# Edge filters of an image tower: full-precision products against split products in the round format

## The edit

The grey image is split into a high part in the round format (`gray_h`, written by ScalarE) and the rest (`gray_l`, written by VectorE), and so are the band matrices, once, at the start. Each of the three full-precision products of a filter becomes three products in the round format: high by high, low weights by high, high weights by low. The halo rows are stored three times, at partitions 0, 32 and 64 (high, high, low), and one product over 70 partitions takes them against edge weights stored in the same places (the high part at 0 and 64, the low part at 32). It is still six DMAs, each now of three shifted rows at once. Both slots share one grey image in three forms and one set of halo rows. The halo copies are issued at the place of `gray_l` in the list instead of that of `gray`.

```diff
-GAP = 640
+GAP = 1472
-CLEARED_FRONT, CLEARED = 10, 20
+CLEARED_FRONT, CLEARED = 8, 18
...
-        band = sb(A, "band", [P, 2, 3, P])
-        edgew = sb(A, "edgew", [6, 2, P])
+        band_h = sb(A, "band_h", [P, 2, 3, P], F32R)
+        band_l = sb(A, "band_l", [P, 2, 3, P], F32R)
+        edgew = sb(A, "edgew", [70, 2, P], F32R)
...
-            z.gray = sb(A, f"gray{s}", [P, NT, HW + 2])
-            z.halo = sb(A, f"halo{s}", [6, NT, HW])
...
+        gray_raw = sb(A, "gray_raw", [P, NT, HW + 2])
+        gray_h = sb(A, "gray_h", [P, NT, HW + 2], F32R)
+        gray_l = sb(A, "gray_l", [P, NT, HW + 2], F32R)
+        halo_rows = sb(A, "halo", [70, NT, HW], F32R)
...
-        EDGES = {3: ["gray"], 8: ["conv0"], 12: ["conv1"], 14: ["sum1"]}
+        EDGES = {3: ["gray"], 5: ["gray_h"], 6: ["gray_l"], 8: ["conv0"], 12: ["conv1"], 14: ["sum1"]}
...
-        THIRD_FRONT = {1: ["gray"], 7: ["conv0"], 8: ["conv1"], ...
+        THIRD_FRONT = {1: ["gray"], 3: ["gray_h"], 4: ["gray_l"], 7: ["conv0"], 8: ["conv1"], ...
-        FIRST_FRONT = {1: ["gray"], 3: ["conv0"], 4: ["conv1"], ...
+        FIRST_FRONT = {0: ["gray"], 1: ["gray_h"], 2: ["gray_l"], 3: ["conv0"], 4: ["conv1"], ...
...
             def halo(i, s):
-                z = slots[s]
                 sp.wait_ge(sem("gray"), i * 2 + s + 1)
-                for dx in range(3):
-                    sp.dma_start(z.halo[dx:dx + 1, 1], z.gray[P - 1:P, 0, dx:dx + HW]).then_inc(sem(f"halo{s}"), 16)
-                    sp.dma_start(z.halo[3 + dx:4 + dx, 0], z.gray[0:1, 1, dx:dx + HW]).then_inc(sem(f"halo{s}"), 16)
+                for row, part in ((0, gray_h), (32, gray_h), (64, gray_l)):
+                    sp.dma_start(halo_rows[row:row + 3, 1].bitcast(F32), three(part[P - 1:P, 0, :].bitcast(F32)))\
+                        .then_inc(sem(f"halo{s}"), 16)
+                    sp.dma_start(halo_rows[row + 3:row + 6, 0].bitcast(F32), three(part[0:1, 1, :].bitcast(F32)))\
+                        .then_inc(sem(f"halo{s}"), 16)
...
-            go_through(sp, {"scatter": gate_up_weights, "load": load, "gray": halo, "xn": residual,
+            go_through(sp, {"scatter": gate_up_weights, "load": load, "gray_l": halo, "xn": residual,
...
+            def gray_high(i, s):
+                act.wait_ge(sem("gray_raw"), i * 2 + s + 1)
+                act.activation(gray_h[:], gray_raw[:], ACT.Copy).then_inc(sem("gray_high"), 1)
...
                 for dx in range(3):
-                    pe.matmul(gbank(i, s, f"conv{f}")[:], band[:, f, dx], z.gray[:, :, dx:dx + HW],
-                              start=(dx == 0), stop=False)
+                    for m, (w, part) in enumerate(((band_h, gray_h), (band_l, gray_h), (band_h, gray_l))):
+                        pe.matmul(gbank(i, s, f"conv{f}")[:], w[:, f, dx], part[:, :, dx:dx + HW],
+                                  start=(dx == 0 and m == 0), stop=False)
                 if f == 0:
                     pe.wait_ge(sem(f"halo{s}"), 16 * 6 * (i + 1))
-                pe.matmul(gbank(i, s, f"conv{f}")[:], edgew[:, f], z.halo[:], start=False, stop=True)\
+                pe.matmul(gbank(i, s, f"conv{f}")[:], edgew[:, f], halo_rows[:], start=False, stop=True)\
                     .then_inc(sem("g_written"), 1)
...
+            link(dve.tensor_copy(band_h[:], band_raw))
+            link(dve.tensor_tensor(band_l[:], band_raw, band_h[:].bitcast(F32), ALU.subtract))
+            dve.wait_ge(sem("edgew"), 16 * 12)
+            link(dve.tensor_copy(edgew[:], edgew_raw))
+            link(dve.tensor_tensor(edgew[32:38], edgew_raw[32:38], edgew[32:38].bitcast(F32), ALU.subtract))
...
             def gray(i, s):
-                wait_met(dve, sem(f"halo{s}"), 96 * i)
...
                 dve.scalar_tensor_tensor(out=g, in0=z.xin[:, :, 2], scalar=GRAY[2], in1=g, op0=ALU.mult,
-                                         op1=ALU.add).then_inc(sem("gray"), 1)
+                                         op1=ALU.add).then_inc(sem("gray_raw"), 1)
+
+            def gray_low(i, s):
+                dve.wait_ge(sem("gray_high"), i * 2 + s + 1)
+                dve.tensor_tensor(gray_l[:], gray_raw[:], gray_h[:].bitcast(F32), ALU.subtract).then_inc(sem("gray"), 1)
```

More of the change, by code:

```diff
@@ L216, in vit_tower @@
         rot_rows = sb(A, "rot", [P, NT, 20 * HD])
+        band_raw = qkv_rows[:].rearrange("p t h d -> p (t h d)").rearrange("p (f x c) -> p f x c", f=2, x=3)
+        edgew_raw = rot_rows[0:70, 0, 0:2 * P].rearrange("p (f c) -> p f c", f=2)
         for z in slots:
@@ L267, in vit_tower @@
         LOAD = {2: ["load"]}
-        THIRD_FRONT = {1: ["gray"], 7: ["conv0"], 8: ["conv1"], 11: ["sum1"], 12: ["norm1"], 13: ["tr_y1"],
+        THIRD_FRONT = {1: ["gray"], 3: ["gray_h"], 4: ["gray_l"], 7: ["conv0"], 8: ["conv1"], 11: ["sum1"], 12: ["norm1"], 13: ["tr_y1"],
                        15: ["qk1", "v1"]}
-        FIRST_FRONT = {1: ["gray"], 3: ["conv0"], 4: ["conv1"], 5: ["sum1"], 6: ["norm1"], 7: ["tr_y1"],
+        FIRST_FRONT = {0: ["gray"], 1: ["gray_h"], 2: ["gray_l"], 3: ["conv0"], 4: ["conv1"], 5: ["sum1"], 6: ["norm1"], 7: ["tr_y1"],
                        8: ["qk1"], 9: ["v1"], 15: ["queries0", "keys0"]}
@@ L305, in run @@
             return mixed
-        FIRST = ([(1, 0, x) for x in ("gray", "cls_norm", "conv0", "cls_turn", "conv1", "cls_qkv", "sum1", "norm1",
+        FIRST = ([(1, 0, x) for x in ("gray", "gray_h", "gray_l", "cls_norm", "conv0", "cls_turn", "conv1", "cls_qkv", "sum1", "norm1",
                                       "cls_keys", "tr_y1", "qk1", "queries0", "keys0", "v1", "cls_rest")]
@@ L479, in _, with three @@
                 for side in range(2):
-                    dst = edgew[3 * side:3 * side + 3, f, (P - 1) * side:(P - 1) * side + 1]
-                    sp.dma_start(dst, scharr[f, 0, 2 * side, :].unsqueeze(1)).then_inc(sem("edgew"), 16)
+                    for row in range(3 * side, 70, 32):
+                        dst = edgew_raw[row:row + 3, f, (P - 1) * side:(P - 1) * side + 1]
+                        sp.dma_start(dst, scharr[f, 0, 2 * side, :].unsqueeze(1)).then_inc(sem("edgew"), 16)
             load(0, 1)
             sp.wait_ge(sem("cleared"), CLEARED_FRONT)
+            def three(row):
+                return bass.AP(row.tensor, row.offset, [list(row.ap[0]), [1, 3], [1, HW]])
             def halo(i, s):
-                z = slots[s]
                 sp.wait_ge(sem("gray"), i * 2 + s + 1)
-                for dx in range(3):
-                    sp.dma_start(z.halo[dx:dx + 1, 1], z.gray[P - 1:P, 0, dx:dx + HW]).then_inc(sem(f"halo{s}"), 16)
-                    sp.dma_start(z.halo[3 + dx:4 + dx, 0], z.gray[0:1, 1, dx:dx + HW]).then_inc(sem(f"halo{s}"), 16)
+                for row, part in ((0, gray_h), (32, gray_h), (64, gray_l)):
[3 more added lines that the diff above has]
+                        .then_inc(sem(f"halo{s}"), 16)
             def store(i, s, a):
@@ L587, in _ @@
         def _(pool):
-            pool.memset(edgew[:], 0.0).then_inc(sem("edgew_clear"), 1)
+            pool.memset(edgew_raw, 0.0).then_inc(sem("edgew_clear"), 1)
+            pool.memset(gray_raw[:], 0.0).then_inc(sem("cleared"), 1)
+            pool.memset(halo_rows[:].bitcast(F32), 0.0).then_inc(sem("cleared"), 1)
             for z in slots:
-                pool.memset(z.gray[:], 0.0).then_inc(sem("cleared"), 1)
-                pool.memset(z.halo[:], 0.0).then_inc(sem("cleared"), 1)
                 pool.memset(z.v[0][:], 1.0).then_inc(sem("cleared"), 1)
@@ L594, in _ @@
                 pool.memset(z.row[:, :, D:ROW], 0.0).then_inc(sem("cleared"), 1)
-            steps = 10
+            steps = CLEARED_FRONT
             for a in range(2):
@@ L792, in _ @@
             share = {"cls_turn": lambda i, s: class_turned(), "cls_rest": lambda i, s: class_rest(),
+                     "gray_h": gray_high,
                      "conv0": lambda i, s: edges(i, s, 0), "conv1": lambda i, s: edges(i, s, 1), "qk1": high1, "v1": values1, "qkv2": rows2, "qk2": high2, "lgt": second_share}
@@ L847, in _ @@
             pe.wait_ge(sem("bands"), 1)
-            pe.wait_ge(sem("edgew"), 64)
             def cmm(name, before, groups):
@@ L1169, in _ @@
                 for dx in range(3):
-                    link(dve.tensor_scalar(band[:, f, dx], shift[:, 0], taps[:, f, 0, dx:dx + 1], None, ALU.mult))
+                    link(dve.tensor_scalar(band_raw[:, f, dx], shift[:, 0], taps[:, f, 0, dx:dx + 1], None, ALU.mult))
                     for dy in range(1, 3):
-                        link(dve.scalar_tensor_tensor(out=band[:, f, dx], in0=shift[:, dy],
-                                                      scalar=taps[:, f, dy, dx:dx + 1], in1=band[:, f, dx],
+                        link(dve.scalar_tensor_tensor(out=band_raw[:, f, dx], in0=shift[:, dy],
+                                                      scalar=taps[:, f, dy, dx:dx + 1], in1=band_raw[:, f, dx],
                                                       op0=ALU.mult, op1=ALU.add))
```

(7 more changed lines are left out.)

## What the kernel has to compute

```python
gray = jnp.einsum('bchw,c->bhw', x, w)[:, None]
edges = jax.lax.conv_general_dilated(gray, scharr, window_strides=(1, 1), padding='SAME', ...)
edge = jnp.sqrt(jnp.square(edges)).sum(axis=1) / 2
h = concatenate([cls_tok, edge], axis=1)
h = h + attention(layernorm(h))          # 16 heads, window of 128
h = h + moe_block(layernorm(h))          # attention (16 heads, 4 key heads), then 8 experts, top 2
```

## Baseline

| | before |
|---|---|
| time, median of 3 runs (lowest, highest) | 1699.2 us (1699.05, 1700.53) |
| profiled execution, its own time | 1701.2 us |
| profiled execution, span of the core | 1699.6 us |
| mean granted TensorE clock | 0.939 of full speed |
| TensorE products busy | 1401.3 us, 82% |
| TensorE weight loads busy (overlap the products) | 1056.1 us, 62% |
| VectorE busy | 881.2 us, 52% |
| ScalarE busy | 543.0 us, 32% |
| GpSimd busy | 399.4 us, 23% |
| chain that ended last, share on TensorE | 57% |

### Profiler output for the unedited kernel

The page is one execution under the profiler, slowest core; times in us unless marked ns, Lnnn a source line. Parts: engine busy times, 40 slices in busy tenths (PEclk is TensorE's granted clock), DMA queues, the critical chain, the costliest instruction groups (busy, mean ns, idle before and its releaser), DMA issues.

```text
span 1699.6 us, 28730 instructions
## 1 busy us (share of the span) xinstructions
PE 1401.3 (82%) x9447; PEld 1056.1 (62%) x9448; DVE 881.2 (52%) x3126; ACT 543.0 (32%) x981; POOL 399.4 (23%) x552
## 2 busy tenths in 40 slices
PE   2576688898898988989988989885607999999994
PEld 0354466667567666666676676664406888888883
DVE  3333366667566666666675666663472333333331
ACT  0121233433334334334343343432242222222221
POOL 6000112121221121221212211211151333333332
PEclk9687899999999999999999999997658999999997
DMA  3222324225234333433342342321344223323224
GB/s 112 75 70 52 98 68 140 80 81 152 69 90 135 95 96 99 125 103 99 100 128 74 109 118 75 97 69 48 121 166 135 47 50 50 50 50 50 50 50 118
DMA packets 74721, 152.65 MB, mean 90 GB/s; under 512 B 14953, under 2 KB 53498, under 8 KB 70202
## 3 DMA queue, kind: packets, MB, share of 16 engines
q1 hardware_dynamic: 60314, 130.76, 26.7%
q0 software_dynamic: 14304, 20.53, 6.5%
HBM read 96.99 MB, written 56.27 MB: 90 GB/s over the span
## 4 chain that ended last, share of the span: by engine, by line
PE 57%; DVE 15%; DMA 10%; issue 5%; ACT 5%; SPq 4%; POOL 3%; POOLq 0%; DVEq 0%; ACTq 0%
PE bank L1114 6%; PE unit L1114 5%; PE bank L929 5%; PE bank L897 5%; DMA qst<-mT 4%; PE bank L979 4%; PE bank L919 3%; PE unit L1003 3%; PE unit L1129 3%; PE bank L1129 3%; PE bank L1016 3%; ACT prob L756 3%; SPq L509 3%; DVE mx L1320 3%; DMA qd<-qhl 2%
## 5 line engine op out<-in xcount | busy, mean ns | idle before, releaser
L756 ACT ACTIVATE prob<-unit 128x768 f32<-128x768 f32 x256 | 207.2, 809 | 170.8 <-PE unit L1006 163.4
L1004 PE MATMUL unit<-qst,kst 128*128 128x256 f32 x512 | 199.5, 419 | 0.0
L1003 PE MATMUL unit<-mask_t,identb 128*128 128x384 bf16 x512 | 172.6, 337 | 11.6 <-DMA qst<-mT 9.5
L1320 DVE TENSOR_REDUCE mx<-unit 128x2 f32<-128x512 f32 (+1 forms) x256 | 174.9, 683 | 4.3 <-PE unit L952 4.3
L941 PE MATMUL bank<-mask_s,identb 128*128 128x260 bf16 x256 | 73.4, 287 | 108.3 <-DVE mx L1316 68.5
L952 PE MATMUL unit<-kst,qst 128*128 128x256 f32 (+1 forms) x512 | 161.9, 375 | 0.0
L951 PE MATMUL unit<-mask_s,identb 128*128 128x256 bf16 (+1 forms) x512 | 140.3, 292 | 17.0 <-DVE mx L1320 10.4
L411 POOL TENSOR_TENSOR idle<-small 128x1 f32<-128x1 f32 x159 | 29.9, 188 | 430.4 <-DVE pos L1508 174.2
L979 PE MATMUL bank<-prob,v 128*17 128x256 f32 (+1 forms) x2048 | 111.3, 336 | 9.9 <-ACT prob L756 8.3
L897 PE MATMUL bank<-gray,band 128*128 128x512 f32 x192 | 91.3, 612 | 32.6 <-DVE gray L1285 32.6
L687 POOL DMA_INDIRECT acc<-yo,orow x72 | 112.6, 1564 | 11.8 <-issue 2.5
(11 more groups left out here) (257 smaller groups left out, 2881.3 us busy)
## 6 DMA issues: line engine op xcount, KB each, us to landing
qst<-qd SPq DMA_DIRECT2D x128, 256.0 KB
kst<-kd SPq DMA_DIRECT2D x64, 258.0 KB, 5.9
qd<-qhl SPq DMA_DIRECT2D x32, 512.0 KB, 2.8
xin<-in_x SPq DMA_DIRECT2D x32, 384.0 KB, 5.2
xt<-hs SPq DMA_DIRECT2D x72, 132.0 KB, 2.1
kd<-khl SPq DMA_DIRECT2D x16, 516.0 KB, 2.9
w13l<-in_w SPq DMA_DIRECT2D x4, 2048.0 KB, 14.1
kst<-kd SPq DMA_DIRECT2D x64, 64.5 KB, 3.1
```

Of the source, the lines that this page charges most:

```text
L756: act.activation(prob[p % 4][:], unit[1][:, :, 0:TC], ACT.Exp).then_inc(sem("exp"), 1)
L1003: pe.matmul(o[:, 0:TC], identb[:], mask_t[:, a], start=True, stop=False)
L1004: pe.matmul(o[:, 0:2 * P], kst[a][:, key_place(n, a), 2:P + 2], qst[a][:, n], start=False, stop=False)
L1320: dve.tensor_reduce(z.mx[:, 1, heads], far[:, :, skip:KC], AX.X, ALU.max).then_inc(sem("max"), 1)
```

## Forecast, written ahead of the run

TensorE, running in program order, was taken to carry the chain of waits. A loss of 18 us over 13 images, plus a start-up of about 5 us less some 3 us, gave 1719 us, range 1694 to 1737.

## On the chip

Slower: a run takes 1.7% more time than it did.

| | before | after |
|---|---|---|
| time, median of 4 runs (lowest, highest) | 1699.9 us (1699.1, 1704.7) | 1731.5 us (1723.2, 1733.9) |
| ratio, 95% interval | | 1.0172 (1.0130 to 1.0213) |
| profiled execution, own time; span | 1701.2; 1699.6 us | 1733.9; 1731.4 us |
| mean granted TensorE clock | 0.939 | 0.924 |
| TensorE products busy | 1401.3 us | 1387.7 us |

The change made the kernel slower by about 32 us, though TensorE is busy 14 us less. The next fence is the chain of waits after the change, at the same image as the earlier trace rows (start us, us, what).

The account below looks back on a forecast made before the run.

Parts of the forecast that it names:

- The products' gain: In each of the 32 filters, round-format products at 0.25 us each save 1.1 us; by that alone 35 us faster.
- When the low part is ready: On VectorE at step 6: the low part ends near 295.1, while TensorE reaches the filter at 294.67.
- How long TensorE stands: Before the first filter's halo product: nine products done by 297.4, last copy landed near 301.4, so 4 us idle.
- The net per image: In the 13-image schedule: 2.0 us lost an image, 26 us in all; taken as 1.4 us, 18 us.
- The start-up: Before the first filter: four more setup operations and a longer chain, about 5 us, less some 3 us won on filters.
- The strongest other way: Low part earlier against TensorE, or stall hiding other waits: the products' gain shows, 1680 us; chance of faster 0.22.

## Afterwards

### Why the prediction was right: late halo copies outweighed the cheaper products

The forecast was 1719 us in a range of 1694 to 1737; the kernel takes 1731.5 us against 1699.9 before. The main cause of the slowdown is the place of the halo copies in the schedule. They came to wait for the grey image's low part; from its end it takes 3.5 us to the last of the six issues and 1.7 us more to the landing of that one. TensorE stood idle 2.8 us an image for them and then ran at half clock for over 3 us. With the low part and the copies moved from step 6 to step 4, and the high part from step 5 to step 4, the kernel took 1668.2 us, 2.1% less than the kernel before and some 63 us less than the changed one. With the full-precision products kept and the copies made late by a VectorE operation of 0.69 us at step 6 it took 1756.7 us, 3.1% more than before.

The times fit together as a square of four, in us for one image of the 13 that this schedule serves:

| | copies early | copies late |
|---|---|---|
| three full-precision products | 66.8 | 70.9 |
| nine products in the round format | 64.1 | 68.9 |

Cheaper products bring 2.6 us with early copies and 2.0 with late ones. Late copies cost 4.1 us with the old products and 4.7 with the new. The traces show where the 0.6 us between them go: with the new products the filter starts 0.73 us after the products ahead of it (12 of 13 images), since it waits for the low part, against 0.14 us with early copies; with the old products it is 0.22 us both times. The other terms are alike. With the new products the wait for the halo rows is 2.8 us and the way from the first filter's halo product to the second's grows by 1.5 us on average; with the old ones it is 2.5 us and 1.4 us, as the clock fell in only 9 of the 13 images but there mostly for longer.

Point by point:

- **The products' gain.** The prediction took 0.25 us for a product in the round format from the expert stage and 1.1 us gained on each filter. They take 0.234 us (2.11 us for nine) and a filter 2.34 us instead of 3.63, a gain of 1.29 us. It was put slightly too small.
- **When the low part is ready.** It was read from the old timeline as 0.4 us after TensorE reaches the filter. After the change TensorE waited 0.35 us for the low part in 12 of the 13 images. The order of the engines was right.
- **How long TensorE stands.** It was put at 4 us, from the median of 3.1 us between an issue and its landing. It was 2.8 us at the image shown. The last copy lands 1.7 us after its issue began; the median before came from copies issued right behind the input load. The same six copies, issued late in the kernel with the old products, landed after 1.7 us by the median. This was the term most over-sized, and the prediction's guess that landings would be shorter was right.
- **The net per image.** It was 2.0 us by the sum and was cut to 1.4 for shorter landings and for other waits that the stall might cover. Measured: 2.1 us. The step that failed is the missing term between them, the clock. In the stall's wake the granted clock fell to 0.50 (1.2 GHz) and 1.7 us of work were lost, in two of the 13 images twice as much. Filling the stall with ten useless products left the halo rows as late as they were, kept the clock at 1.00, and brought 19 us back, 1.5 us an image. Two errors, a stall 1.2 us too long and no fall of the clock, nearly cancelled in the sum; that 2.0 meets 2.1 so closely is luck. The forecast time, with 1.4 us an image in it, was 12.5 us too low, and a stall of the right length without the fall would have put it lower still.
- **The start-up.** It was put at 2 us net. At the 4th image's first filter the changed kernel was 6.4 us behind, and 5.0 at the 3rd image's, before any of the 13 waits. That is not one cost that can be laid at the change's door: at the 3rd image's first filter three kernels with the same work up to there stood at 173.7 (the changed one), 171.1 (stall filled) and 168.2 us (copies early), and the kernel before at 168.8. The start-up differs by 5 us and more from execution to execution. What the longer set-up costs by itself was not tried.
- **The strongest other way** said that an earlier low part would let the gain show, at 1680 us. It did not happen, but it names what the kernel with the copies early then did, at 1668 us.

The Trainium skill, page "TensorE: Matmul & The Clock Gate", section "What's actually happening", says that the array's default is the throttled rate and that recent activity releases it, and that the moment of the switch varies from run to run. This case's traces agree with the first: the granted clock was 0.50 behind an idle stretch of 2.8 us and back at 1.00 behind more than 3 us of work. For the second they show a moment that varies from image to image of one execution: behind two idle stretches of 2.5 us in one kernel once the fall and once none. No run here shows how it varies from run to run.

### What to carry to other kernels

When a change puts one more operation between a producer and a copy, look first at how long the copy was early, and move the new operation and the copy to where the old copy stood; here this one line of the schedule turned 1.7% slower into 2.1% faster. A wait of TensorE can cost more than its length: behind the waits of 2.5 to 2.8 us here the clock fell in 22 of 26 images of two kernels, so look at the granted clock of the stretch behind the wait and add what it shows to the sum. A TensorE that gets faster meets its inputs sooner: its gain is had in full only where every input of the stage has slack for it, here 2.6 us an image with early copies against 2.0 with late ones.

### What the runs showed of the hardware

- A product of 512 columns costs 0.234 us in the round format and 0.86 us in full precision (2.58 us for three), a ratio of 3.7, at full clock. The Trainium skill, page "FP8 and Floating Point Precision", section "TensorE Precision Notes", gives true FP32 four passes through the array; the measured ratio comes near four.
- In the round format the halo product over 70 partitions took 0.23 us, as much as one over 128. In full precision the halo product over 6 partitions took 1.05 us, longer than the 0.86 us of one over 128; why was not tried.
- An idle stretch of 2.8 us on TensorE was followed by 3 us and more at a granted clock of 0.50, worth 1.7 us. Ten useless products in the stretch avoided it, so in this kernel idling was dearer than useless work.
- A DMA of three shifted rows took 0.63 to 0.67 us to issue by the medians, one of a single row 0.59 us; six of the former one behind the other took 4.1 us, longer than the 1.7 us in which the last one landed.
